# Feature-major gate and output projection in an attention and binary-feed-forward layer on 8 cores

## The chip, the cores and the metric

The program runs on the 8 cores of one Trainium2 chip, two dies of four cores. Each core computes one of the 8 sequences of the batch by itself, with all weights loaded by itself; there is no traffic between cores. The metric is the device time of one execution on the slowest core, in microseconds.

## The reference

For each sequence x of 2048 tokens by 1024 features:

```python
xn = _layernorm(x, axis=-1)
s = _L0_attn_ref(xn, in_proj_w, out_proj_w)     # 16 heads, rotary, causal window of 250
# _conn_dense(k, h) = h @ where(k, 1, -1)
h = jnp.concatenate([xn, -xn], axis=-1)
h = jax.nn.relu(s0 * _conn_dense(k0, h)) * 2    # 2048 -> 4096
h = jax.nn.relu(s1 * _conn_dense(k1, h)) * 2    # 4096 -> 4096
h = s2 * _conn_dense(k2, h)                     # 4096 -> 1024
x = x + s * _silu(h)
```

`s` is the attention's output after the projection `out_proj_w`; the three connection layers have weights of +1 and -1, held as booleans.

## The kernel before, in words

The kernel is written as lists of instructions for each engine. A small scheduler records which buffer each instruction reads and writes and derives the semaphore waits; every engine then executes its own list strictly in the order in which it was recorded. All matmuls are recorded by the helper `mm` (L339), all TensorE transposes by `transp` (L344), all loads and stores that SyncE issues by `dma` (L332). SyncE's list is one queue: a transfer that has to wait holds back all that stand behind it. Eight semaphores are shared in turn by its transfers.

The stages come one after the other on TensorE. First the layer norm, with transposes in float32 that bring xn into feature-major form (L418 to L436). Then the projections of q, k and v, and the attention, 16 x 16 small units, beneath which VectorE converts the boolean weights to bf16 and SyncE writes them to the DRAM scratch tensors w0s, w1s and w2s. Then 128 transposes of the attention's result (a_t to a_f, evicted at L703), then the output projection, then the feed-forward layers for four blocks of 512 tokens (`nt`).

The output projection (L709 to L734): eight chunks of wo, each 128 input features by 1024 output features, are loaded into one staging buffer `wo_st` and cast by ScalarE into `wo_bf` (L716), which holds all of them. The scheduler knows `wo_bf` as one buffer, so that the first matmul waits for all eight casts. For each of 16 token tiles and 2 halves of the output features, 8 matmuls with a 128-token piece of a_f as stationary operand and 512 columns of wo_bf as moving operand are summed into a PSUM bank. VectorE copies it to `s_t` (L732), which is token-major: partitions are tokens.

The feed-forward for one block is called F0, F1 and F2 here. Weights pass through three slabs of 6144 bytes a partition (768 KB in all each), used in turn by `next_slab`. Matmuls go in rounds over the output, of three PSUM banks each, with two sets of banks used in turn (`next_banks`). F0 (L779) computes 32 tiles of 128 features in rounds of 3, one w0 slab a round. F1 (L814) does the same with four w1 slabs a round. In both the slab is the stationary operand, 512 tokens are the moving one, and a slab holds only the 384 columns that the round needs (8 chunks of 128 input features, 24 matmuls).

F2 (L849) is token-major. Its eight units are (token tile `tt` of 4, half `og` of the 1024 features). A unit takes 32 matmuls with a 128-token piece of t2 as stationary and 512 columns of w2 as moving operand. In a round of three units, w2 is read whole, in 11 slabs of three chunks by 1024 columns, so that a slab has 9 matmuls; three rounds (3, 3 and 2 units) read w2 three times for each block. At the end of a round each unit passes from ScalarE (silu, L891) to VectorE (times s_t, L896; plus x, L902). The rows of x come in two buffers `xrl`, loaded at a round's start; a tile's output row block is stored when its second half is done.

The order of the blocks is fixed by L914 to L929: F0 and F1 of a block, then the rounds of F2 of that block ahead of F0 of the next.

## Time and profile before

| | us |
|---|---|
| median of 2 runs | 2811.23 |
| the two runs | 2726.64 and 2895.81 |
| profiled execution | 2722.73 |
| its span, first to last instruction, slowest core (5) | 2721.0 |
| spans of the 8 cores | 2698.5 to 2721.0 |
| TensorE busy, weight loads beside it | 1937.5, 862.5 |
| VectorE busy | 799.8 |
| ScalarE busy | 420.8 |

PE is TensorE, PEld its weight loads, DVE VectorE, ACT ScalarE, POOL GpSimd, SP SyncE and SPq its transfer issues. Lines L are those of the kernel before. "Idle before" is the time for which the engine stood still directly ahead of an instruction, and the arrow names what ended most of it. A matmul's own duration (mean 379 ns) overlaps that of its neighbours; the busy time of a group divided by its count is what one costs in a stream. The clock is the TensorE clock that was granted, 1.00 being 2.4 GHz.

### The profile page before, as it was taken

How to read it: one execution, taken by the hardware profiler on the slowest of the kernel's cores; microseconds unless marked ns; L12 is line 12 of the kernel's file. 1: busy time of each engine (PE TensorE's matmuls, PEld its weight loads, DVE VectorE, ACT ScalarE, POOL GpSimd, SP SyncE). 2: the span in 40 equal slices, each digit the busy share in tenths (PEclk: the TensorE clock that was granted, in tenths of full speed). 3: DMA queues.
4: the chain of work that ended last, by engine and by line, in shares of the span. 5: the costliest groups of instructions: out<-in, count | busy, mean ns of one | idle time of the engine just before them, and what ended most of it. 6: DMA issues, size and time to landing. Idle time of an engine off the chain costs nothing.

```text
span 2721.0 us, 39501 instructions; the slowest of 8 cores (2698.5 to 2721.0 us)
## 1 busy us (share of the span) xinstructions
PE 1937.5 (71%) x9126; PEld 862.5 (32%) x9126; DVE 799.8 (29%) x1649; ACT 420.8 (15%) x1218; POOL 67.9 (2%) x132
## 2 busy tenths in 40 slices
PE   0255575234335796999975799975899975899974
PEld 0222232111112343444432344432344422344421
DVE  0457762344445893310110211010310010310011
ACT  1320013344345791000000000000000000000000
POOL 0000000111111000000000000000000000000000
PEclk9999997555555558999997999998899998899988
DMA  4121114766665303255567555567455567555566
GB/s 159 64 84 39 39 47 147 232 225 224 238 229 169 102 2 89 82 151 155 155 191 240 168 153 151 152 214 252 141 155 152 155 216 236 154 153 152 150 221 232
DMA packets 327680, 426.48 MB, mean 157 GB/s; under 512 B 11290, under 2 KB 236828, under 8 KB 326940
## 3 DMA queue, kind: packets, MB, share of 16 engines
q1 hardware_dynamic: 309020, 365.24, 43.6%
q0 software_dynamic: 18432, 58.73, 6.6%
q8 instruction: 79, 1.29, 0.2%
q14 instruction: 149, 1.22, 0.2%
HBM read 335.84 MB, written 58.72 MB: 145 GB/s over the span
## 4 chain that ended last, share of the span: by engine, by line
PE 55%; DMA 28%; DVE 8%; issue 5%; ACT 2%; SPq 1%; DVEq 0%; POOL 0%; ACTq 0%; POOLq 0%
PE psf L339 54%; DMA slab<-w2s 9%; DMA cvA<-k 6%; DMA w1s<-cvA 4%; DVE swp L462 2%; DMA cvC<-k0b 2%; DVE T L606 1%; DVE tr L465 1%; PE psf L344 1%; DMA w0s<-cvA 1%; DMA w2s<-cvA 1%; DMA wv_st<-wv 1%; DMA wo_st<-wo 1%; DVE cvA L531 1%; DMA slab<-w0s 1%
## 5 line engine op out<-in xcount | busy, mean ns | idle before, releaser
L339 PE MATMUL psf<-t,slab 128*128 128x512 bf16 x4096 | 884.9, 379 | 0.2 <-DMA slab<-w1s 0.2
L339 PEld LDWEIGHTS psf<-t,slab 128*128 128x128 bf16 x4096 | 400.7, 98 | 483.7 <-issue 0.7
L339 PE MATMUL psf<-slab,t 128*128 128x512 bf16 x1024 | 259.7, 408 | 192.4 <-DMA slab<-w2s 192.1
L344 PE MATMUL psb<-ident_bf,Pe 128*128 128x128 bf16 x720 | 117.1, 295 | 290.9 <-ACT Pe L615 289.1
L843 DVE TENSOR_SCALAR t<-psf,s012b 128x512 bf16<-128x512 f32 x128 | 88.4, 746 | 796.1 <-PE psf L339 796.1
L339 PE MATMUL psf<-xn_f,slab 128*128 128x512 bf16 x1024 | 227.9, 386 | 36.4 <-DMA slab<-w0s 35.4
L891 ACT ACTIVATE gbuf<-psf,s012b 128x512 f32<-128x512 f32 x32 | 21.1, 686 | 1273.5 <-PE psf L339 1258.6
L339 PEld LDWEIGHTS psf<-slab,t 128*128 128x128 bf16 x1024 | 99.7, 103 | 351.9 <-issue 267.6
L615 ACT ACTIVATE Pe<-T,mneg 128x384 bf16<-128x384 f32 (+2 forms) x256 | 165.2, 645 | 278.9 <-DVE T L606 186.1
L339 PE MATMUL psf<-xn_f,wqkbf 128*128 128x512 bf16 x512 | 120.9, 381 | 86.5 <-DVE tr L465 86.5
L344 PEld LDWEIGHTS psb<-ident_bf,Pe 128*128 128x128 bf16 x720 | 57.7, 118 | 322.7 <-issue 306.0
L339 PEld LDWEIGHTS psf<-xn_f,slab 128*128 128x128 bf16 x1024 | 101.5, 99 | 162.7 <-issue 46.2
L602 DVE TENSOR_REDUCE mneg<-psf 128x1 f32<-128x384 f32 (+2 forms) x256 | 132.8, 519 | 41.9 <-PE psf L339 41.5
L896 DVE TENSOR_TENSOR pbuf<-gbuf,s_t 128x512 f32<-128x512 f32 x32 | 22.1, 690 | 414.9 <-ACT gbuf L891 414.9
L806 DVE TENSOR_SCALAR t<-psf,s012b 128x512 bf16<-128x512 f32 x128 | 88.3, 745 | 168.7 <-PE psf L339 168.7
L606 DVE TENSOR_TENSOR T<-psf,maskT 128x384 f32<-128x384 f32 (+2 forms) x256 | 133.4, 521 | 0.0
L644 ACT COPY PeT<-psb 128x384 bf16<-128x384 bf16 (+2 forms) x256 | 128.0, 500 | 0.1
L339 PE MATMUL psf<-k_f,q_f 64*128 64x384 bf16 (+2 forms) x256 | 121.4, 476 | 0.0
L531 DVE TENSOR_SCALAR cvA<-cvA 128x2048 bf16<-128x2048 bf16 (+1 forms) x96 | 57.9, 603 | 195.9 <-DMA cvA<-k 195.4
L339 PEld LDWEIGHTS psf<-xn_f,wqkbf 128*128 128x128 bf16 x512 | 46.3, 98 | 160.8 <-issue 114.7
L665 ACT ACTIVATE a_t<-psf,rec 128x64 bf16<-128x64 f32 x256 | 89.1, 348 | 0.5 <-PE psb L344 0.3
L339 PE MATMUL psf<-v_t,PeT 128*128 128x64 bf16 x720 | 84.4, 238 | 2.4 <-ACT PeT L644 0.7
(51 smaller groups left out, 883.7 us busy)
## 6 DMA issues: line engine op xcount, KB each, us to landing
slab<-w1s SPq DMA_DIRECT2D x160, 768.0 KB, 5.8
slab<-w2s SPq DMA_DIRECT2D x120, 768.0 KB, 6.4
cvA<-k POOLq DMA_DIRECT2D x64, 512.0 KB, 4.0
w1s<-cvA SPq DMA_DIRECT2D x64, 512.0 KB, 3.4
slab<-w0s SPq DMA_DIRECT2D x40, 768.0 KB, 5.5
xbuf<-x SPq DMA_DIRECT2D x16, 512.0 KB, 3.3
wqkst<-wqk SPq DMA_DIRECT2D x16, 512.0 KB, 3.2
cvA<-k0a POOLq DMA_DIRECT2D x16, 512.0 KB, 4.4
```

The source lines that it names most:

```text
L339: e.matmul(o, l, r, start=st, stop=sp),
L344: lambda e, o=out, i=inp, d=ident: e.transpose(o, i, d),
L462: sch.op("vector", lambda e, bank=bank: e.stream_shuffle(sb_swp[:], bank[:, 0:512], swmask), reads=(bb,), writes=(b_swp,), tag=f"rp_sh{m}_ ...
L465: sch.op("vector", lambda e, bank=bank, ctab=ctab, cs=cs: e.tensor_mul(sb_tr1[:], bank[:, 0:512], ctab[:, cs]), reads=(bb, b_cs), writes=( ...
L531: sch.op("vector", lambda e: e.tensor_scalar(sb_cvA[ia][:, 0:n], sb_cvA[ia][:, 0:n], 2.0, -1.0, op0=ALU.mult, op1=ALU.add), reads=(b_cvA[i ...
L602: sch.op("vector", lambda e, bank=t["bank"], slot=slot, jj0=jj0: e.reduce_max(sb_mng[:, slot:slot + 1], bank[:, jj0 * 128:384], axis=AX.X, ...
L606: sch.op("vector", lambda e, bank=t["bank"], t1s=t1s, jj0=jj0: e.tensor_add(t1s, bank[:, jj0 * 128:384], sb_mask[:, jj0 * 128:384]), reads ...
L615: sch.op("scalar", lambda e, t1s=t1s, pes=pes, slot=slot: e.activation(pes, t1s, AF.Exp, bias=sb_mng[:, slot:slot + 1], accum_out=sb_smx[: ...
L644: sch.op("scalar", lambda e, pets=pets, pbank=t["pbank"], jj0=jj0: e.copy(pets, pbank[:, jj0 * 128:384]), reads=(t["bpbank"],), writes=(b_ ...
L665: lambda e, d=dst, bank=t["bank"], slot=slot: e.activation(d, bank[:, 384:448], AF.Copy, scale=sb_rec[:, slot:slot + 1]),
L806: sch.op("vector", lambda e, d=dst2, bk=bk: e.tensor_scalar(d, psf[bk][:, 0:512], sb_sb2[:, 0:1], 0.0, op0=ALU.mult, op1=ALU.max), reads=( ...
L843: sch.op("vector", lambda e, d=dst, bk=bk: e.tensor_scalar(d, psf[bk][:, 0:512], sb_sb2[:, 1:2], 0.0, op0=ALU.mult, op1=ALU.max), reads=(b ...
```

## The change

Three things change. The output projection turns to feature-major: wo is laid out on the host as 8 blocks of 128 output features, each block holding all 1024 input features; a block is loaded and cast into the two pairs of buffers that the projections of q and k used (`wqkst`, `wqkbf`), and is the stationary operand for 512 tokens at a time. `s_t` then has features on its partitions. F2 turns likewise: 8 tiles `m3` of 128 output features, in rounds of 3, 3 and 2; w2's columns are the stationary operand and 512 tokens of t2 the moving one; each round reads only its own columns of w2, in four slabs of 8 chunks. As s*g now has features on its partitions, each product is transposed back on TensorE in four 128x128 pieces into the PSUM bank from which the silu was read, and VectorE adds each piece to the row block `outb`. Four `outb` buffers replace two `outb` and two `xrl`: at F2's start they are filled with the block's rows of x, at its end all four are stored. The slabs are declared to depend on the buffers `wqkst` and `wqkbf`, beneath which two of them lie.

```diff
-    dwo = nc.dram_tensor("wo", [8, 128, 1024], F32, kind="ExternalInput")
+    dwo = nc.dram_tensor("wo", [8, 128, 8, 128], F32, kind="ExternalInput")
...
-    for kc in range(8):
-        dma("sync", sb_wos[:], dwo.ap()[kc], writes=(b_wos,), tag=f"ldwo{kc}")
-        sch.op("scalar",
-               lambda e, kc=kc: e.copy(sb_wob[:, kc * 1024:(kc + 1) * 1024],
-                                       sb_wos[:]),
-               reads=(b_wos,), pwrites=(b_wob,), tag=f"cwo{kc}")
-    for tt in range(NTT):
-        for og in range(2):
...
+    for mo in range(8):
+        stg, bstg = sb_wqs[mo % 2], b_wqs[mo % 2]
+        wb, bwb = sb_wqb[mo % 2], b_wqb[mo % 2]
+        dma("sync", stg[:], dwo.ap()[mo], writes=(bstg,), tag=f"ldwo{mo}")
+        sch.op("scalar", lambda e, wb=wb, stg=stg: e.copy(wb[:], stg[:]),
+               reads=(bstg,), writes=(bwb,), tag=f"cwo{mo}")
+        for nt in range(4):
...
             for kc in range(8):
-                mm(bank[:, 0:512],
-                   sb_af[:, kc * 2048 + tt * 128: kc * 2048 + tt * 128 + 128],
-                   sb_wob[:, kc * 1024 + og * 512: kc * 1024 + og * 512 + 512],
+                mm(bank[:, 0:512], wb[:, kc * 128:(kc + 1) * 128],
+                   sb_af[:, kc * 2048 + nt * 512: kc * 2048 + nt * 512 + 512],
                    kc == 0, kc == 7,
...
     for i2 in range(3):
-        b_slab[i2].absorb([b_cvA[0], b_cvA[1], b_cvC[0], b_cvC[1]] + b_T1)
+        b_slab[i2].absorb([b_cvA[0], b_cvA[1], b_cvC[0], b_cvC[1],
+                           b_wqs[0], b_wqs[1], b_wqb[0], b_wqb[1]] + b_T1)
...
     def f2_round_emitters(nt):
-        units = [(tt, og) for tt in range(4) for og in range(2)]
         outs = []
+
+        def em_pre(nt=nt):
+            for j in range(4):
+                gt = nt * 4 + j
+                dma("sync", sb_ob[j][:], dx.ap()[gt * 128:(gt + 1) * 128, :],
+                    writes=(b_ob[j],), tag=f"ldxo{nt}_{j}")
+        outs.append(em_pre)
         for rnd in rounds(8, 3):
...
-                for g in rounds(32, 3):
-                    wg = len(g)
+                for g in range(4):
                     slab, bslab = next_slab()
-                    src = dw2s.ap()[g[0]:g[0] + wg, :, :].rearrange("c p f -> p c f")
+                    src = dw2s.ap()[g * 8:(g + 1) * 8, :,
+                                    rnd[0] * 128: rnd[0] * 128 + w * 128]
...
                             mm(psf[bk][:, 0:512],
-                               sb_t2[:, kc * 512 + tt * 128: kc * 512 + tt * 128 + 128],
-                               slab[:, kci * 1024 + og * 512:
-                                    kci * 1024 + og * 512 + 512],
+                               slab[:, kci * w * 128 + widx * 128:
+                                    kci * w * 128 + widx * 128 + 128],
+                               sb_t2[:, kc * 512:(kc + 1) * 512],
...
+                    for j in range(4):
+                        transp(psf[bk][:, j * 128:(j + 1) * 128],
+                               pb[:, j * 128:(j + 1) * 128], sb_idf[:],
+                               reads=(bpb, b_const),
...
+                    for j in range(4):
+                        osl = sb_ob[j][:, m3 * 128:(m3 + 1) * 128]
+                        sch.op("vector",
+                               lambda e, osl=osl, bk=bk, j=j: e.tensor_add(
+                                   osl, psf[bk][:, j * 128:(j + 1) * 128], osl),
...
+        def em_post(nt=nt):
+            for j in range(4):
+                gt = nt * 4 + j
+                dma("sync", dout.ap()[gt * 128:(gt + 1) * 128, :], sb_ob[j][:],
+                    reads=(b_ob[j],), pwrites=(b_out,), tag=f"stout{nt}_{j}")
+        outs.append(em_post)
```

The instructions move in three places. The first is SyncE's queue from the last loads of wo to the first loads of w0; `sem_tensor` is the semaphore that TensorE raises, `sem_sync_d` those of SyncE's own transfers. Before:

```order
L332 DMA wo_st<-wo 128x1024 [waits sem_sync_d5,sem_sync_d4,sem_scalar]
L332 DMA wo_st<-wo 128x1024 [waits sem_sync_d6,sem_sync_d5,sem_scalar]
L332 DMA slab_74<-w0s 128x8x384 [waits sem_gpsimd_d5,sem_gpsimd_d7,sem_vector]
L332 DMA slab_75<-w0s 128x8x384
L332 DMA slab_73<-w0s 128x8x384
```

The same place after the change:

```order
L327 DMA wqkst_54<-wo 128x1024 [waits sem_sync_d5,sem_sync_d3,sem_scalar]
L327 DMA wqkst_55<-wo 128x1024 [waits sem_sync_d6,sem_sync_d4,sem_scalar]
L327 DMA slab_72<-w0s 128x8x384 [waits sem_gpsimd_d5,sem_gpsimd_d7,sem_sync_d5,sem_sync_d6,sem_scalar,sem_vector,sem_tensor]
L327 DMA slab_73<-w0s 128x8x384
L327 DMA slab_71<-w0s 128x8x384
```

The first w0 load has gained waits, that for TensorE among them, and the two loads behind it stand still with it.

The second place is TensorE's queue where a round of F2 ends and the next begins (t_46 is t2, ident_f the identity for transposes). Before, at the end of the first round of a block:

```order
L339 MATMUL psf<-slab_73,t_46 128x512 x9
L339 MATMUL psf<-slab_74,t_46 128x512 x9
L339 MATMUL psf<-slab_75,t_46 128x512 x9
L339 MATMUL psf<-slab_73,t_46 128x512 x6
L339 MATMUL psf<-slab_74,t_46 128x512 x9
```

The same place after the change:

```order
L334 MATMUL psf<-t_46,slab_73 128x512 x24
L339 MATMUL psf<-ident_f,pbuf_76 128x128 x4
L339 MATMUL psf<-ident_f,pbuf_77 128x128 x4
L339 MATMUL psf<-ident_f,pbuf_76 128x128 x4
L334 MATMUL psf<-t_46,slab_71 128x512 x24
```

A slab has 24 matmuls where it had 9, and twelve transposes stand between the rounds, which wait for the products (pbuf).

The third place is SyncE's queue at the end of F2 of a block. Before:

```order
L332 DMA slab_74<-w2s 128x2x1024 [waits sem_sync_d2,sem_tensor]
L332 DMA out<-outb_81 128x1024 [waits sem_vector]
L332 DMA slab_75<-w0s 128x8x384 [waits sem_sync_d3,sem_tensor]
L332 DMA slab_73<-w0s 128x8x384 [waits sem_sync_d4,sem_tensor]
```

The same place after the change:

```order
L327 DMA slab_72<-w2s 128x8x256 [waits sem_sync_d2,sem_tensor]
L327 DMA out<-outb_78 128x1024 [waits sem_vector]
L327 DMA out<-outb_79 128x1024 [waits sem_sync_d6,sem_vector]
L327 DMA out<-outb_80 128x1024 [waits sem_sync_d7,sem_vector]
L327 DMA out<-outb_81 128x1024 [waits sem_sync_d0,sem_vector]
L327 DMA slab_73<-w0s 128x8x384 [waits sem_sync_d3,sem_tensor]
```

Four stores, each waiting for VectorE's last adds, now stand ahead of the next block's first w0 load, where one stood.

## Rows read from the trace of the kernel before

**Rows 1.** The page: busy time of the engines, and the chain by line.

```profile
PE 1937.5 (71%) x9126; PEld 862.5 (32%) x9126; DVE 799.8 (29%) x1649; ACT 420.8 (15%) x1218; POOL 67.9 (2%) x132
...
PE psf L339 54%; DMA slab<-w2s 9%; DMA cvA<-k 6%; DMA w1s<-cvA 4%; DVE swp L462 2%; DMA cvC<-k0b 2%; DVE T L606 1%; DVE tr L465 1%; PE psf L344 1%; DMA w0s<-cvA 1%; DMA w2s<-cvA 1%; DMA wv_st<-wv 1%; DMA wo_st<-wo 1%; DVE cvA L531 1%; DMA slab<-w0s 1%
```

**Rows 2.** Groups by line: shapes, count | busy us, mean ns | idle before, releaser.

```profile
L339 PE MATMUL psf<-t,slab 128*128 128x512 bf16 x4096 | 884.9, 379 | 0.2 <-DMA slab<-w1s 0.2
...
L339 PE MATMUL psf<-slab,t 128*128 128x512 bf16 x1024 | 259.7, 408 | 192.4 <-DMA slab<-w2s 192.1
```

**Rows 3.** Table by stretch: length, engines' busy us (instructions), clock, DMA share, GB/s.

```profile
1391.30:1517.00 125.70, 65.07 (x258) 25.11 (x257) 12.22 (x18) 6.57 (x9) 0.00 (x0) 0.84 0.69 226
...
2601.30:2721.00 119.70, 65.83 (x257) 25.29 (x255) 12.30 (x18) 5.28 (x8) 0.00 (x0) 0.84 0.69 227
sum 492.70, PE 257.78 PEld 98.81 DVE 47.71 ACT 22.42 POOL 0.00; mean PE 64.45 PEld 24.70 DVE 11.93 ACT 5.60 POOL 0.00
```

**Rows 4.** Timeline around the output projection: start us, us, instruction, count [idle before].

```profile
1019.89 1.03 ACT L716 CAST wo_bf<-wo_st 128x1024 bf16<-128x1024 f32 x1
...
1034.73 0.61 PE L344 MATMUL psb<-ident_bf,a_t 128*128 128x128 bf16 x8 [0.74 <-DVE a_f L703]
...
1054.62 1.04 ACT L716 CAST wo_bf<-wo_st 128x1024 bf16<-128x1024 f32 x1 [6.34 <-DMA wo_st<-wo]
...
1055.81 57.77 PE L339 MATMUL psf<-wo_bf,a_f 128*128 128x512 bf16 x256 [20.47 <-ACT wo_bf L716]
...
1114.52 3.83 PE L339 MATMUL psf<-xn_f,slab 128*128 128x512 bf16 x17 [0.94 <-DVE s_t L732]
```

**Rows 5.** The page's transfers: count, KB each, median us from issue to landing.

```profile
slab<-w0s SPq DMA_DIRECT2D x40, 768.0 KB, 5.5
...
wo_st<-wo SPq DMA_DIRECT2D x8, 512.0 KB, 3.2
```

**Rows 6.** Timeline from the second block's last F2 matmul to the third block's F0.

```profile
1904.75 2.32 PE L339 MATMUL psf<-slab,t 128*128 128x512 bf16 x10 [1.12 <-DMA slab<-w2s]
...
1907.74 0.69 DVE L896 TENSOR_TENSOR pbuf<-gbuf,s_t 128x512 f32<-128x512 f32 x1 [36.01 <-ACT gbuf L891]
...
1911.02 0.35 SPq L332 DMA_DIRECT2D out<-outb  x1
1911.76 4.07 SPq L332 DMA_DIRECT2D slab<-w0s  x3
1919.60 5.65 PE L339 MATMUL psf<-xn_f,slab 128*128 128x512 bf16 x15 [12.53 <-DMA slab<-w0s]
```

**Rows 7.** Timeline in the layer norm: scaled rows, their eight transposes, the first eviction.

```profile
91.30 0.75 DVE L416 TENSOR_SCALAR xbuf<-xbuf,lnst 128x1024 f32<-128x1024 f32 x1 [1.05 <-ACT lnst L414]
...
92.31 1.94 PE L344 MATMUL psf<-ident_f,xbuf 128*128 128x128 f32 x8 [4.04 <-DVE xbuf L416]
93.49 0.59 ACT L431 CAST xn_f<-psf 128x512 bf16<-128x512 f32 x1 [2.29 <-PE psf L344]
```

**Rows 8.** Groups by line and shape: the smallest adds with a PSUM operand.

```profile
L606 DVE TENSOR_TENSOR T<-psf,maskT 128x128 f32<-128x128 f32 x16 | 4.5, 278 | 0.0
```

**Rows 9.** Table by stretch, as rows 3: layer norm, attention, two in F2.

```profile
110.00:130.00 20.00, 7.12 (x31) 5.60 (x29) 10.49 (x18) 10.01 (x22) 0.00 (x0) 1.00 0.26 85
1000.00:1017.00 17.00, 16.62 (x103) 7.52 (x101) 16.79 (x44) 17.00 (x60) 0.00 (x0) 0.50 0.01 2
1428.00:1434.00 6.00, 0.04 (x1) 0.07 (x2) 0.00 (x0) 0.00 (x0) 0.00 (x0) 0.50 0.91 288
...
1437.00:1440.00 3.00, 3.00 (x10) 1.08 (x9) 0.00 (x0) 0.00 (x0) 0.00 (x0) 0.58 0.16 27
```

**Rows 10.** Timeline of the program's end.

```profile
2711.53 2.33 PE L339 MATMUL psf<-slab,t 128*128 128x512 bf16 x10 [0.54 <-DMA slab<-w2s]
...
2717.80 0.35 SPq L332 DMA_DIRECT2D out<-outb  x1
```

More of the change, by code:

```diff
@@ L277, in build_nc @@
     sb_pb = [r4(f"pbuf{i}", [128, 512], F32, 22528 + i * 2048) for i in range(2)]
-    sb_ob = [r4(f"outb{i}", [128, 1024], F32, 26624 + i * 4096) for i in range(2)]
-    sb_xr = [r4(f"xrl{i}", [128, 1024], F32, 34816 + i * 4096) for i in range(2)]
+    sb_ob = [r4(f"outb{i}", [128, 1024], F32, 26624 + i * 4096) for i in range(4)]
     psf = [nc.alloc_psum_tensor(f"psf{i}", [128, 512], F32) for i in range(6)]
@@ L325, in build_nc @@
     b_pb = [B(f"pb{i}") for i in range(2)]
-    b_ob = [B(f"ob{i}") for i in range(2)]
-    b_xr = [B(f"xr{i}") for i in range(2)]
+    b_ob = [B(f"ob{i}") for i in range(4)]
     b_out = B("out_dram")
@@ L719, in build_nc @@
-    for tt in range(NTT):
-        for og in range(2):
-            bank = psf[(tt * 2 + og) % 4]
-            bb = b_psf[(tt * 2 + og) % 4]
+    for c8 in range(8):
+        b_st[c8].absorb([b_q[c8], b_k[c8]])
+    for mo in range(8):
[5 more added lines that the diff above has]
+        for nt in range(4):
+            bank = psf[(mo * 4 + nt) % 4]
+            bb = b_psf[(mo * 4 + nt) % 4]
@@ L736, in build_nc @@
     if "s_t" in ddbg:
-        dma("sync", ddbg["s_t"].ap(), sb_st[:], reads=tuple(b_st), pwrites=(b_dbg,), tag="dbg_s")
+        dma("sync", ddbg["s_t"].ap(), sb_st[:], reads=tuple(b_st[:8]), pwrites=(b_dbg,), tag="dbg_s")
     if "w0s" in ddbg:
@@ L871, in em @@
-                    for kci in range(wg):
-                        kc = g[0] + kci
-                        for widx, u in enumerate(rnd):
-                            tt, og = units[u]
+                        reads=tuple(b_w2s[g * 8:(g + 1) * 8]), writes=(bslab,),
+                        tag=f"f2ld{nt}_{rnd[0]}_{g}")
+                    for kci in range(8):
+                        kc = g * 8 + kci
+                        for widx, m3 in enumerate(rnd):
                             bk = banks[widx]
@@ L974, in _prep @@
     wv = np.ascontiguousarray(win[2048:].T.reshape(8, 128, 1024))
-    wo = np.ascontiguousarray(wout.T.reshape(8, 128, 1024))
+    wo = np.ascontiguousarray(
+        wout.T.reshape(8, 128, 8, 128).transpose(2, 1, 0, 3))
     k0 = np.ascontiguousarray(np.asarray(L0_ffn_k0)).view(np.uint8)
```

72 lines of the change are left out of this document (24 added, 48 removed).

## The prediction

> **What bounds the kernel now.** I read the page's totals and chain first, then the groups of instructions, then a table by stage, then the timeline at the few places where TensorE stands still. TensorE is busy 71% of the span, and the chain of work that ended last names two things only for the second half of the program: the matmuls of L339 (54%) and the transfer slab<-w2s (9%) [rows 1]. The groups say where these two stand against each other. The 4096 matmuls of the second connection layer (psf<-t,slab, "F1" below) take 884.9 us and waited 0.2 us in all; the 1024 of the third layer (psf<-slab,t, "F2") take 259.7 us and waited 192.4 us, 192.1 of it for w2 slabs [rows 2]. So F1 shows what a matmul stage costs when its slabs arrive in time, 884.9 / 4096 = 0.216 us a matmul, and F2 is the same stage held up by its own loads. The reader should see from [rows 3] how long F2 lasts: the four stretches from F1's last matmul to the next stage's first (the last one to the span's end) are 125.7 to 119.7 us, 492.7 us together, with PE busy about half of each and the core's transfers at some 227 GB/s. Outside F2 one more wait counts: before the output projection TensorE stood 20.5 us until the eighth cast of wo, while the transposes before it were done at 1035.3 [rows 4]. VectorE and ScalarE have room throughout the second half; they matter only where TensorE will wait for them.
>
> **Output projection.** Before, all 8 chunks of wo pass through one staging buffer, load then cast then load, and the first matmul needs all of them. After, the first group needs one 128-column block of wo, whose cast is free to run as soon as ScalarE has finished attention (its first wo cast stands at 1019.9), since two blocks can be loaded before that. The matmuls can then follow the last transposes at 1035.4 and not at 1055.8: 20.5 us less. Later blocks are hidden: a block has 32 matmuls, 6.9 us, against a load of 3.2 us [rows 5] and a cast of 1.04 [rows 4], with two buffers. The count of matmuls (256), of casts (8) and of evictions (32) stays. There is a second, smaller part. After an idle stretch matmuls run at the lower clock for a while: in [rows 6] the 15 matmuls after a 12.5 us wait take 5.65 us, where 15 x 0.216 = 3.24 us would do, so a cold start costs 2.4 us. With the wait gone, this start is warm: another -2.4. Bounds: -20.5 (start stays cold) to -22.9; I take -22.9.
>
> **First w0 load.** The staging buffers now lie under the slabs, so the three slabs must wait until the projection's last matmul has read its weights. Before, that load was issued at 1049 beneath the projection, and its first matmul waited 0.9 us, for an eviction [rows 4]. Now it is issued at the projection's end and nothing covers it: a w0 slab lands 5.5 us after its issue [rows 5], so PE stands about 5.7 us, 4.8 more than before, and the clock probably falls: +2.4. I take +7.2; bounds +4.8 (no fall) and +9.5 (a landing of 7.8 us as at 1911.76 in [rows 6], and the fall).
>
> **F2, its matmuls.** Each round used to load all of w2 (11 slabs a round, 33 a stretch, three passes over 8 MB). Now a round loads only the columns it multiplies, in the shape that F1 uses, and a stretch has 12 slabs. A slab carries 24 matmuls where it carried 9, 5.2 us of work per 768 KB, exactly F1's ratio, and F1 waited 0.2 us over 4096 matmuls. I therefore price the 256 matmuls of a stretch at F1's 0.216 us: 55.3 us, with no wait inside a round.
>
> **F2, the new chain at each round's end.** The product s*g is now in feature order, so each of the round's units (3, 3 and 2 in a stretch) is transposed on TensorE in four 128x128 float32 pieces, and VectorE adds these one by one to the x rows. TensorE's queue has the transposes ahead of the next round's matmuls, and VectorE's queue has the adds of one unit ahead of the product of the next: units go one after the other, and TensorE waits through them. Take E as the end of the round's last matmul. The trace has each link. Product one starts 0.67 us after E (1907.74 against 1904.75 + 2.32) and takes 0.69 [rows 6]. A float32 transpose group starts 0.26 us after the VectorE instruction that it waits for, and its fourth result is used 1.18 us after the start; eight of them last 1.94 us, so they follow each other by 0.217 us [rows 7]. Four adds of 128x128 with a PSUM operand at 278 ns each [rows 8], overlapping a little as neighbours do, make 0.9 us. One unit is 0.69 + 0.26 + 1.18 + 0.9 = 3.03 us. With three units the third product starts at E + 6.73, its transposes at E + 7.68, and the next matmul at E + 8.55: a gap of 8.6 us, twice a stretch, 17.2 us. Nothing hides it, as PE has no other work queued. Bound below 8.0 (adds fully overlapped), above 12.7 (see the clock, below).
>
> **F2, its ends.** At the start, the four x loads (2 MB) go into SP's queue after F1's last w1 slab and ahead of the first w2 slab. In F1's last round a slab has 16 matmuls, 3.45 us, so PE has 10.4 us of work left when w1's last slab, the x rows and the w2 slab (3.4 MB) are called for. At the 288 GB/s of [rows 9] that is 11.8 us, and 2.8 us more for the part of a landing that is not bytes (5.5 less 0.79 MB / 288): a wait of 4.2 us at worst by this sum. Before, with two x loads, the same sum gives 0.6 and less was seen. I take 3, bounds 0 and 6.
>
> At the end, the last round has two units: its second transposes end near E + 5.5, the adds run from E + 5.8 to E + 6.7, and the four stores leave SP at E + 6.2 to E + 8.4, 0.74 us apart as store and load are in [rows 6]. Behind them stands the next w0 load, at E + 9.2 (before: 1911.76, E + 4.7). Before, 7.84 us passed from there to the first matmul with one store ahead, against 5.5 for the median w0 slab, so a store of 0.5 MB ahead costs up to 2.3 us. If the four stores cost nothing, the matmul comes at E + 14.7; if their 2.1 MB go first at 288 GB/s, at E + 6.2 + 7.3 + 5.5 = E + 19.0. I take E + 18, as the row with one store shows the dearer case. The Trainium skill ("DMA: Bandwidth & Descriptors", section "Queues, rings and completion order") says that each DMA engine consumes a ring's descriptors in order, which speaks for the later end; by it the sum is 1 us a stretch longer, and by the opposite 3.3 us shorter. At the program's end, where the store was issued 3.9 us after E and the span ended 3.2 us later [rows 10], the four stores end between E + 8.4 + 3.2 = 11.6 and E + 6.2 + 7.3 + 3.2 = 16.7; I take E + 14.
>
> **Sum.** A stretch: 3 + 55.3 + 17.2 + 18 = 93.5, three times; the last 3 + 55.3 + 17.2 + 14 = 89.5. Together 370.0 against 492.7: -122.7. With -22.9 and +7.2 the change is -138.4 us. The profiled execution took 2722.7 us (span 2721.0 and 1.7 around it), so 2584.3. That execution stands at the lower of the two runs shown (2726.6) and 3.1% under their median, which is only the middle between 2726.6 and 2895.8; my time is for an execution like the profiled one. About 2%, 54 us, is what a measurement of this kernel can tell from no change, so faster means under some 2668.
>
> **Rivals.** First, the clock falls in the gaps. In F2 now, PE stood idle for 12 to 14 us between rounds and came back at 0.50 of full speed, 1.2 GHz [rows 9]. If the new gaps do the same, two of the three transpose groups in a gap run at half speed (8 x 0.21 = 1.7 us) and the next round starts cold (2.4): 4.1 us for each of 8 gaps, 33 us, hence 2617. Against it: in the layer norm PE had bursts of eight such transposes with idle stretches of about 4 us between, 7.12 us busy in 20, and the granted clock stayed 1.00 [rows 9]; the new gap has a burst of about 1 us in every 3, the same share, and shorter idle stretches. The Trainium skill ("TensorE: Matmul & The Clock Gate", section "HAM oscillation — how this bites in real kernels") tells of a kernel that fell back to the low clock at every tile because its bursts stood between waits; that is this rival, the layer norm's rows speak against it here. Chance 0.22.
>
> Second, on the other side: the clock falls at the first gap and stays low through F2. The attention stage shows that a low clock can last: 0.50 in 1000 to 1017 with PE busy 16.62 of 17 us [rows 9]. Each F2 matmul would take 512 columns at 1.2 GHz, 0.427 us: 256 x 0.211 = 54 us more a stretch, 216 in all, 33 more in the gaps: 2833, slower by 4%. The gain is used up once 138.4 / 0.211 = 656 of F2's 1024 matmuls run low. Against it, each cold start in F2 recovered while the matmuls ran (0.58 on the way in 1437 to 1440, [rows 9]). Chance 0.03.
>
> Third, the transfers gathered at a stage's ends take the dear bound everywhere: 3 us more at each start, 2 at each end, about 20 us, so 2604. Chance 0.10.
>
> Fourth, the change doesn't do what it says: the narrower rows (768 bytes, where they were 2 KB) make w2 slabs so slow that F2 stays bound by them and the time within 2%. F1 reads rows of the same width at the rate it needs, so I give this and anything unseen 0.05. My own case has 0.60.
>
> **The numbers.** All low bounds together: 3 x 86 + 82.9 for the stretches (no start wait, gaps of 8.0, ends at 14.7 and 11.6), -22.9 and +4.8, give 2722.7 - 170 = 2553. All high bounds: 3 x 106.5 + 103.2 (wait 6, gaps with the clock's 4 us, ends at 20 and 16.7), -20.5 and +9.5, give 2642. The range 2553 to 2642 holds my case, the first and the third rival. Faster by over 2%: the own case, these two, less a little: 0.91. Within 2%: 0.05. Slower: 0.04.
>
> **What would show it.** Right: idle for w2 falls from 192 us to under 20; the w2 loads are 48 and not 132; a gap of 8 to 9 us in the middle of each F2 with three transpose groups about 3 us apart; granted clock near 1.00 there; a first projection matmul right after the last transposes, and a wait of about 6 us before the first w0 matmul. Wrong: F2's matmuls above 0.22 us each, a granted clock of 0.5 beyond the start of a round, or a wait for w0 after F2 of more than 20 us.

## The result and the profile after

| | before | after |
|---|---|---|
| median, us | 2729.31 (10 runs, 2716.87 to 2936.04) | 2631.02 (11 runs, 2601.64 to 2834.23) |
| ratio, 95% interval | | 0.9593 [0.9548, 0.9638] |
| profiled execution, us | 2722.73 | 2624.75 |
| last transposes of attention to the end, mean of 8 cores, us | 1677.9 (1673.8 to 1685.7) | 1568.4 (1559.3 to 1579.9) |

The kernel became faster by 4.1%, 111 us by the ratio, which leaves out the executions in which the cores of a die ran at a lower clock (the tops of both ranges are such); by the two medians it is 98 us. The forecast was 2584 us (2553 to 2642) and 138 us saved; the median lies in the range, in its upper half. The last row of the table is read from the timelines of all 8 cores, and it is the measure used below: the change works behind the attention, whose end has nearly the same mean before and after (1030.4 and 1031.7 us), while on the cores of this one execution it lay between 1009.0 and 1045.7 (before: 1020.2 to 1036.7). The slowest core decides the time, so that this spread enters it; in the profiles of the experiments below, which all have the change, it is between 15 and 39 us wide. On this measure the change saves 109.5 us.

The page of the kernel after, totals, chain by line, groups and transfers (columns as in [rows 1, 2, 5]; `mm` is now L334, `transp` L339 and `dma` L327):

```profile
PE 1947.0 (74%) x9254; PEld 885.6 (34%) x9254; DVE 805.2 (31%) x1745; ACT 420.4 (16%) x1218; POOL 68.3 (3%) x132
...
PE psf L334 60%; DMA cvA<-k 7%; DMA w1s<-cvA 4%; PE psf L339 2%; DVE T L601 2%; DVE swp L457 2%; DMA slab<-w2s 2%; DMA cvC<-k0b 2%; DVE tr L460 1%; DMA slab<-w0s 1%; DMA wv_st<-wv 1%; DVE cvA L526 1%; DMA out<-outb 1%; DMA w2s<-cvA 1%; DVE pbuf L885 1%
...
L334 PE MATMUL psf<-t,slab 128*128 128x512 bf16 x5120 | 1130.4, 384 | 17.4 <-DMA slab<-w2s 15.8
...
L334 PE MATMUL psf<-xn_f,slab 128*128 128x512 bf16 x1024 | 229.0, 388 | 60.2 <-DMA slab<-w0s 60.2
...
slab<-w2s SPq DMA_DIRECT2D x32, 768.0 KB, 6.4
```

F1 and F2 have one form now and stand in one row of 5120. Its wait for w2 is 15.8 us, where F2 waited 192.1 [rows 2], and the share of slab<-w2s in the chain fell from 9% to 2% [rows 1]. New in the chain are out<-outb and pbuf. The wait for w0 is 60.2 us over four blocks. The same table by stretch as [rows 3], F1's last matmul to the next stage's first, on the slowest core (7):

```profile
1385.27:1489.86 104.59, 66.58 (x290) 30.64 (x290) 13.44 (x42) 6.46 (x9) 0.00 (x0) 0.84 0.37 116
...
2528.60:2623.20 94.60, 67.47 (x289) 30.66 (x288) 13.44 (x42) 5.17 (x8) 0.00 (x0) 0.85 0.32 105
sum 401.54, PE 268.75 PEld 122.68 DVE 53.87 ACT 21.99 POOL 0.00; mean PE 67.19 PEld 30.67 DVE 13.47 ACT 5.50 POOL 0.00
```

492.7 us became 401.5 here (mean of the 8 cores: 488.0 and 391.6), the transfers fell from 226 to some 113 GB/s, and still PE is busy for only two thirds of a stretch: 269 of 401 us. The rest is no longer the transfers' rate. One stretch in its pieces, first the gap behind the first round, by the timeline of core 7 (columns as in [rows 4]):

```profile
1391.05 22.34 PE L334 MATMUL psf<-t,slab 128*128 128x512 bf16 x96 [5.77 <-DMA slab<-w2s]
...
1413.04 1.28 ACT L880 ACT_TABLE_LOAD   x1 [327.20 <-PE psf L334]
...
1415.12 0.69 DVE L885 TENSOR_TENSOR pbuf<-gbuf,s_t 128x512 f32<-128x512 f32 x1 [28.54 <-ACT gbuf L880]
...
1415.96 0.63 PE L339 MATMUL psf<-ident_f,pbuf 128*128 128x128 f32 x4 [2.57 <-DVE pbuf L885]
...
1416.70 0.88 DVE L899 TENSOR_TENSOR outb<-psf,outb 128x128 f32<-128x128 f32 x4 [0.88 <-PE psf L339]
1417.50 0.68 DVE L885 TENSOR_TENSOR pbuf<-gbuf,s_t 128x512 f32<-128x512 f32 x1
...
1418.32 1.09 PE L339 MATMUL psf<-ident_f,pbuf 128*128 128x128 f32 x4 [1.73 <-DVE pbuf L885]
...
1421.15 1.09 PE L339 MATMUL psf<-ident_f,pbuf 128*128 128x128 f32 x4 [1.74 <-DVE pbuf L885]
...
1422.03 3.24 PE L334 MATMUL psf<-t,slab 128*128 128x512 bf16 x8
```

The chain of product, transposes and adds stands as the prediction wrote it: one unit starts 2.4 or 2.8 us after the other, and the next round's matmuls come 8.6 us after 1413.39. (1.3 us of this is a table load of ScalarE that only the first block has; the first gaps of the other blocks take 7.1 to 7.4 us in the mean.) But the same four transposes take 0.63 us first and 1.09 us later, and the next round begins with eight matmuls in 3.24 us, 0.41 us each. The table by stretch says why (clock ahead of the DMA share):

```profile
1418.30:1422.00 3.70, 1.94 (x8) 1.56 (x9) 1.48 (x5) 0.00 (x0) 0.00 (x0) 0.50 0.02 4
1422.00:1425.30 3.30, 3.30 (x11) 1.25 (x9) 0.88 (x4) 0.00 (x0) 0.00 (x0) 0.58 0.00 0
1425.30:1443.00 17.70, 17.70 (x83) 8.02 (x82) 0.00 (x0) 0.00 (x0) 0.00 (x0) 1.00 0.34 104
```

The granted clock was 0.50, 1.2 GHz, behind the first transposes and came back only in the next round. The end of F2, by the chain of the same core (start, us, what):

```profile
1472.66 2.67 DMA out<-outb
...
1475.44 2.67 DMA out<-outb
...
1478.23 3.24 DMA out<-outb
...
1482.81 6.91 DMA slab<-w0s
...
1489.86 5.16 PE psf L334 x16
```

Each store starts only when the one before it has landed, 2.7 to 3.2 us each, and the w0 load stands behind all of them: 17.7 us in which PE does nothing. The projection and its end, by the timeline:

```profile
1042.65 0.61 PE L339 MATMUL psb<-ident_bf,a_t 128*128 128x128 bf16 x8 [0.74 <-DVE a_f L698]
...
1043.10 3.19 PE L334 MATMUL psf<-a_f,wqkbf 128*128 128x512 bf16 x14
```

```profile
1098.60 4.49 SPq L327 DMA_DIRECT2D slab<-w0s  x3
...
1106.76 1.86 PE L334 MATMUL psf<-xn_f,slab 128*128 128x512 bf16 x4 [8.25 <-DMA slab<-w0s]
```

The first matmul follows the transposes without a wait, where 20.47 us stood [rows 4], and 14 matmuls in 3.19 us are warm. The w0 load is issued at the projection's end, and here PE waits 8.25 us for it (mean of the 8 cores 6.5).

### The profile page after: what moved, and what is told of

It is laid out like the page before. It is cut to its first block, busy times and chain, and to the rows that moved or that the text cites. A ratio compares the mean times of both kernels' runs of the same rounds, so it can differ in the third digit from the quotient of the medians.

```text
span 2623.2 us, 40112 instructions; the slowest of 8 cores (2574.2 to 2623.2 us)
## 1 busy us (share of the span) xinstructions
PE 1947.0 (74%) x9254; PEld 885.6 (34%) x9254; DVE 805.2 (31%) x1745; ACT 420.4 (16%) x1218; POOL 68.3 (3%) x132
## 4 chain that ended last, share of the span: by engine, by line
PE 63%; DMA 20%; DVE 9%; issue 5%; ACT 2%; DVEq 0%; SPq 0%; POOL 0%; ACTq 0%; POOLq 0%
PE psf L334 60%; DMA cvA<-k 7%; DMA w1s<-cvA 4%; PE psf L339 2%; DVE T L601 2%; DVE swp L457 2%; DMA slab<-w2s 2%; DMA cvC<-k0b 2%; DVE tr L460 1%; DMA slab<-w0s 1%; DMA wv_st<-wv 1%; DVE cvA L526 1%; DMA out<-outb 1%; DMA w2s<-cvA 1%; DVE pbuf L885 1%
## 5 line engine op out<-in xcount | busy, mean ns | idle before, releaser
L334 PE MATMUL psf<-t,slab 128*128 128x512 bf16 x5120 | 1130.4, 384 | 17.4 <-DMA slab<-w2s 15.8
L334 PEld LDWEIGHTS psf<-t,slab 128*128 128x128 bf16 x5120 | 506.9, 99 | 637.9 <-issue 49.2
L339 PE MATMUL psb<-ident_bf,Pe 128*128 128x128 bf16 x720 | 117.3, 295 | 300.5 <-ACT Pe L610 298.7
L334 PE MATMUL psf<-xn_f,slab 128*128 128x512 bf16 x1024 | 229.0, 388 | 60.2 <-DMA slab<-w0s 60.2
L334 PE MATMUL psf<-xn_f,wqkbf 128*128 128x512 bf16 x512 | 121.6, 382 | 86.3 <-DVE tr L460 86.3
L339 PEld LDWEIGHTS psb<-ident_bf,Pe 128*128 128x128 bf16 x720 | 57.8, 118 | 332.2 <-issue 315.9
L334 PEld LDWEIGHTS psf<-xn_f,slab 128*128 128x128 bf16 x1024 | 101.7, 100 | 186.7 <-issue 71.0
L334 PE MATMUL psf<-k_f,q_f 64*128 64x384 bf16 (+2 forms) x256 | 121.5, 476 | 0.0
L334 PEld LDWEIGHTS psf<-xn_f,wqkbf 128*128 128x128 bf16 x512 | 46.5, 98 | 161.2 <-issue 115.2
L334 PE MATMUL psf<-v_t,PeT 128*128 128x64 bf16 x720 | 84.5, 238 | 2.3 <-ACT PeT L639 0.7
L339 PE MATMUL psf<-ident_f,xbuf 128*128 128x128 f32 x128 | 31.0, 423 | 62.8 <-DVE xbuf L411 62.8
L334 PEld LDWEIGHTS psf<-v_t,PeT 128*128 128x128 bf16 x720 | 45.5, 117 | 82.8 <-issue 82.7
```

The source lines that it names most:

```text
L334: e.matmul(o, l, r, start=st, stop=sp),
L339: lambda e, o=out, i=inp, d=ident: e.transpose(o, i, d),
```

## The experiments

All start from the kernel after the change and undo or mend one of its parts. "Behind attention" is the time from the last transposes to the end, mean of 8 cores; after: 1568.4. It comes from one profiled execution of each kernel, whose cores can lie 20 us apart and more, so that a difference of some 10 us rests on the pieces measured inside. The ratios rest on three to five executions of each; unchained's is the least certain (three, from 2589.91 to 2626.59 us).

| kernel | behind attention, us | ratio to before, 95% |
|---|---|---|
| after | 1568.4 | 0.9593 [0.9548, 0.9638] |
| opwait | 1578.8 | 0.9657 [0.9590, 0.9723] |
| slabdeps | 1558.6 | 0.9574 [0.9524, 0.9625] |
| heater | 1553.1 | 0.9498 [0.9455, 0.9540] |
| unchained | 1550.4 | 0.9539 [0.9409, 0.9668] |
| xearly | 1549.2 | 0.9480 [0.9435, 0.9525] |
| w0first | 1515.4 | 0.9386 [0.9332, 0.9440] |
| defer | 1512.2 | 0.9401 [0.9325, 0.9478] |
| best | 1409.3 | 0.8984 [0.8934, 0.9034] |

**opwait**: the old wait ahead of the projection, alone.

```diff
-        dma("sync", stg[:], dwo.ap()[mo], writes=(bstg,), tag=f"ldwo{mo}")
-        sch.op("scalar", lambda e, wb=wb, stg=stg: e.copy(wb[:], stg[:]),
-               reads=(bstg,), writes=(bwb,), tag=f"cwo{mo}")
+        dma("sync", sb_wos[:], dwo.ap()[mo], writes=(b_wos,), tag=f"ldwo{mo}")
+        sch.op("scalar",
+               lambda e, mo=mo: e.copy(sb_wob[:, mo * 1024:(mo + 1) * 1024],
+                                       sb_wos[:]),
+               reads=(b_wos,), pwrites=(b_wob,), tag=f"cwo{mo}")
+    for mo in range(8):
+        wb, bwb = sb_wob[:, mo * 1024:(mo + 1) * 1024], b_wob
```

> Edit: the kernel after the change, but the output projection again has one staging buffer and one buffer of eight casts that is waited for as a whole; the slabs lie free of the staging then, so the first w0 load runs beneath the projection. Theory: the first term of the sum, alone: TensorE stands 20.5 us ahead of the projection and starts it cold (57.8 us and not 55.4), and the first w0 wait of 6.5 and F0's cold start of 2 go: 20.5 + 2.4 - 6.5 - 2 = 14 us longer, of the time from the last transposes of the attention to the end; the time 2645. Rival: attention's end, not the casts, sets the projection's start, so that the wait comes out below 5 us and the time at 2631 or, with the w0 wait gone, at 2623.

The timeline of its slowest core (7) at the projection:

```profile
1026.28 0.61 PE L343 MATMUL psb<-ident_bf,a_t 128*128 128x128 bf16 x8 [0.74 <-DVE a_f L702]
...
1047.12 58.12 PE L338 MATMUL psf<-a_f,wo_bf 128*128 128x512 bf16 x256 [20.24 <-ACT wo_bf L715]
```

The wait is back: 20.24 us here and 19.0 in the mean of the 8 cores, and the 256 matmuls take 57.3 us in the mean and not 55.4. The w0 wait fell to 0.94. The stretch grew by 10.4 us, not 14: 19.0 + 1.9 against 6.5 - 0.9 + 2 is 13.3, and the other 3 us lie in the waits of the later blocks, which vary from run to run by as much. The first term of the sum holds; the rival, which put the wait below 5 us, falls. Read from the other side, opwait has the old wait and the new F2, and is 99.1 us faster behind attention than the kernel before: the turn of F2 is most of the gain. No run undoes that turn alone. The times alone (0.9657 and 0.9593) can't tell the two kernels apart.

**slabdeps**: each slab waits only for the staging that lies under it.

```diff
-        b_slab[i2].absorb([b_cvA[0], b_cvA[1], b_cvC[0], b_cvC[1],
-                           b_wqs[0], b_wqs[1], b_wqb[0], b_wqb[1]] + b_T1)
+        b_slab[i2].absorb([b_cvA[0], b_cvA[1], b_cvC[0], b_cvC[1]] + b_T1)
+    b_slab[1].absorb([b_wqs[0]])
+    b_slab[2].absorb([b_wqs[1], b_wqb[0]])
...
-    slab_i = [0]
+    slab_i = [2]
```

> Edit: each slab depends only on the staging buffers that lie under it, and the first w0 load takes a slab with no live buffer beneath. Theory: the 6.5 us that TensorE stands before the first w0 matmul (mean of the 8 cores) come from the load being held until the projection's last matmul; with the load free to run beneath the projection the wait falls to 1 us or less, and the F0 stage that follows starts warm (57.4 to about 55.5 us). From the projection's start to the program's end 1568.5 becomes 1560 to 1562; the time 2631 becomes about 2623, which is less than the cores' spread. Rival: the load is held by something else (the conversion of w0, the traffic of wo), then the wait stays at 5 to 7 us and the stretch at 1568.

The timeline of its slowest core (1):

```profile
1080.81 19.27 SPq L327 DMA_DIRECT2D slab<-w0s  x3
...
1107.49 2.75 PE L334 MATMUL psf<-xn_f,slab 128*128 128x512 bf16 x12 [0.94 <-DVE s_t L723]
```

The load is issued 26.7 us ahead of its use, and the wait is 0.94 us on all 8 cores, for the eviction as in [rows 4]; the F0 behind it takes 55.4 us and not 57.3. Behind attention it is 9.8 us fewer, 7.5 of them this wait and this cold start. The wait was made by the dependency, as the second term said.

**unchained**: each store has its own entry in the scheduler's list of buffers, so that it no longer waits for the store before it.

```diff
-    b_out = B("out_dram")
+    b_outs = [B(f"out_dram{t}") for t in range(16)]
...
-                    reads=(b_ob[j],), pwrites=(b_out,), tag=f"stout{nt}_{j}")
+                    reads=(b_ob[j],), pwrites=(b_outs[nt * 4 + j],),
+                    tag=f"stout{nt}_{j}")
```

> Each of the 16 stores names an output buffer of its own, so that none waits for the store ahead of it; all else is the changed kernel. Theory (the four stores at F2's end leave one behind the other's landing, since all name one output buffer): from the first store's issue to the w0 load's issue 10.2 us becomes about 3 (four issues 0.74 apart), the w0 matmul comes 14 to 18 us after F2's last matmul and not 20.9, the end of the program 12 to 14 us after its last F2 matmul and not 16.4; 10 to 25 us less in all. Rival (the 2 MB ahead in the rings set it, whatever the issue): w0 is issued early but lands late, 12 us or more after its issue, the distance stays 19 to 21 us, the time within 6 us of the changed kernel.

The timeline of its slowest core (2) at the first block's end; F2's last matmul ended at 1463.36:

```profile
1468.62 2.89 SPq L327 DMA_DIRECT2D out<-outb  x4
1472.40 3.69 SPq L327 DMA_DIRECT2D slab<-w0s  x3
1478.76 4.45 PE L334 MATMUL psf<-xn_f,slab 128*128 128x512 bf16 x12 [10.63 <-DMA slab<-w0s]
```

The four stores leave in 2.89 us, where 9.26 had passed, and from F2's last matmul to the first w0 matmul it is 16.0 us in the mean of 24 block ends, where it was 20.9; the program's end is 12.1 us and was 16.4. Behind attention 18.0 us fewer. So the chain of stores cost 5 us an end. What is left is the w0 load. In the mean of the 24 ends it is issued 9.1 us after F2's last matmul, where it was 14.9, and from its issue to its first use it takes 6.9 us, where it took 6.0 with three of the stores landed. So four stores directly ahead in the queue cost the load some 0.9 us, and waiting for them had cost 5.8.

**w0first**: the four stores are issued behind the first three w0 loads of the next block.

```diff
-        for em in pending_f2:
+        for em in pending_f2[:-1]:
             em()
-        for em in f0_round_emitters(nt):
+        for i, em in enumerate(f0_round_emitters(nt)):
             em()
+            if i == 2 and pending_f2:
+                pending_f2[-1]()
```

> The four stores of a block are issued behind the first three w0 loads of the next block and not ahead of them; the stores still wait for one another. Theory (the 20.9 us from F2's last matmul to the first w0 matmul is the queue: the w0 load stands behind stores that wait for the last adds): the w0 slabs land under F2, what is left is the two units' chain of 5 to 6 us, and F0 starts warm: 15 us and some 2 of clock less, three times, 45 to 55 us in all. Rival (the stores only move: they hold the queue for 10 us, and F0's fourth slab is late): F0 waits 5 us or more inside, the gain is 15 to 30 us.

The timeline of its slowest core (4), first block's end:

```profile
1449.90 7.27 SPq L327 DMA_DIRECT2D slab<-w0s  x3
...
1460.88 0.63 PE L339 MATMUL psf<-ident_f,pbuf 128*128 128x128 f32 x4 [1.74 <-DVE pbuf L885]
1461.34 15.70 PE L334 MATMUL psf<-xn_f,slab 128*128 128x512 bf16 x71
1461.99 9.19 SPq L327 DMA_DIRECT2D out<-outb  x4
```

The loads run under F2's last matmuls, F0's first matmul follows the last transposes directly, and 71 matmuls in 15.70 us are warm. 20.9 us became 4.5. But three slabs carry only these first 72 matmuls, and the fourth w0 load stands behind the stores, which are still chained (9.19 us). Core 0 at the third block's end:

```profile
2164.34 35.35 SPq L327 DMA_DIRECT2D slab<-w0s  x8
2171.50 28.82 PE L334 MATMUL psf<-xn_f,slab 128*128 128x512 bf16 x125 [2.70 <-DMA slab<-w0s]
```

At the fourth slab TensorE waits 0.9 us in the mean of the 24 ends, and 2.7 at most, so that F0 takes 57.0 us there, where it took 57.6 and would take 55.4 warm. An end gained 16.4 + 0.6 = 17.0 us, and behind attention it is 53.0 us fewer. The rival was right on the place of the wait and wrong on its size (5 us or more).

**xearly**: the four x loads are issued in the fifth round of F1.

```diff
+            if rnd[0] == 12:
+                for j in range(4):
+                    gt = nt * 4 + j
+                    dma("sync", sb_ob[j][:], dx.ap()[gt * 128:(gt + 1) * 128, :],
+                        writes=(b_ob[j],), tag=f"ldxo{nt}_{j}")
...
-        outs.append(em_pre)
```

> The four x loads of a block are issued in the fifth round of F1 and not behind its last w1 slab; all else is the changed kernel. Theory (the wait of 2.9 us at F2's start is the x rows' 2 MB ahead of the first w2 slab): it falls under 0.3 us, the last w1 slabs are not late either, 10 to 16 us less in all. Rival (the last F1 round's short slabs give the w2 load too little lead, x rows or not): 2 us or more stay, the time within 5 us of the changed kernel.

The groups by line of its slowest core (1):

```profile
L334 PE MATMUL psf<-t,slab 128*128 128x512 bf16 x5120 | 1123.3, 383 | 1.5 <-DMA slab<-w1s 1.5
```

The wait of 17.4 us is down to 1.5, none of it for w2, and F2's first round runs on from F1 warm, 20.9 us where it took 22.1 in the mean: 19.2 us fewer behind attention, with the smallest spread of all (1547 to 1552). That is more than the 10 to 16 us expected, which had left out this cold start. The x rows were the start wait, of which one block's mean was 2.9 us.

**heater**: 20 matmuls whose result nobody reads (identity times t2, into idle banks) stand in each gap between rounds, ahead of the transposes.

```diff
+                    if w == 3:
+                        ho = 3 - banks[0]
+                        for hi in range(6 if widx == 0 else 7):
+                            mm(psf[ho][:, 0:512], sb_idb[:], sb_t2[:, 0:512],
+                               True, True, reads=(b_const, b_t2[0]),
+                               writes=(b_psf[ho],), tag=f"heat{nt}_{m3}_{hi}")
```

> In the gaps behind the two three-unit rounds of F2, 6, 7 and 7 matmuls (128x512, identity times t2, results never read) stand ahead of the three groups of transposes and fill the time in which TensorE waited; all else is the changed kernel. Theory (the clock falls in the gap because TensorE stands idle there, and the last transposes and the start of the next round run at 1.2 GHz): with 160 matmuls more the gaps stay near 7 us, all transposes of a unit take 0.63 us and none 1.09, the second round falls from 22.6 to 20.8 us and the third from 15.8 to 14.0: 12 to 20 us less. Rival (the rounds are longer for another reason: late slabs, or weights that follow a float32 transpose): rounds stay at 22 and 15.7, the time is the same or up to 10 us longer.

The timeline and the table by stretch of its slowest core (7), second block:

```profile
1792.03 0.63 PE L339 MATMUL psf<-ident_f,pbuf 128*128 128x128 f32 x4 [0.22 <-DVE pbuf L885]
1792.50 1.67 PE L334 MATMUL psf<-t,ident_bf 128*128 128x512 bf16 x7
...
1794.39 0.63 PE L339 MATMUL psf<-ident_f,pbuf 128*128 128x128 f32 x4 [0.22 <-DVE pbuf L885]
1794.86 5.34 PE L334 MATMUL psf<-t,slab 128*128 128x512 bf16 x24
```

```profile
1788.20:1794.80 6.60, 6.15 (x33) 3.07 (x32) 3.65 (x11) 1.79 (x3) 0.00 (x0) 1.00 0.42 121
1794.80:1815.80 21.00, 21.00 (x101) 9.56 (x99) 0.98 (x4) 0.39 (x1) 0.00 (x0) 1.00 0.29 89
```

The chain of the gap is as long as ever, but the clock stays at 1.00 and every transpose group in the gaps takes 0.63 us. The gaps shrink from 7.7 and 7.1 us to 6.9 and 6.5, and the rounds behind them, 22.6 and 15.8 in the mean before, are 20.88 and 13.98 us on all 8 cores and in all 4 blocks, without exception: 32 matmuls more take 6.90 us more, 0.216 each. So what made F2's rounds longer than F1's price was the clock, not the loads, which are the same here. 160 matmuls more, and 15.3 us fewer.

**defer**: the transposes and adds of a three-unit round stand behind the first, second and third slab of the next round.

```diff
+                    if deferred:
+                        deferred.pop(0)()
...
+                if w == 3:
+                    ep_a(0, rnd[0])
+                    ep_a(1, rnd[1])
+
+                    def hook0():
+                        ep_b(0, rnd[0])
+                        ep_a(2, rnd[2])
+                    deferred.extend([hook0, lambda: ep_b(1, rnd[1]),
+                                     lambda: ep_b(2, rnd[2])])
```

Here `ep_a` is silu and product of a unit, `ep_b` its transposes and adds.

> Edit: in the two rounds of three units, the transposes of a unit and its adds are recorded behind the first, second and third slab of the next round, where the product is ready long before; the last round is as it was. Theory: the gaps (7.7 and 7.1 us) are waits of TensorE on VectorE's chain and nothing else, and the cold rounds behind them follow from them. Then the gaps become three transpose groups of 0.63 us each (1.9 us in a round), the second and third round fall from 22.6 and 15.8 us to the 20.9 and 14.0 of a warm clock: (14.8 - 3.8) + 1.7 + 1.8 = 14.5 us a stretch, 58 in all: projection start to end 1568.5 to about 1510, the time 2631 to about 2573. Rival 1: the cold rounds come from the transposes themselves or from F2's loads, not from the gaps: then only the 11 us of the gaps go, 44 us, and the time is about 2587. Rival 2: the deferred transposes meet a new wait on the product or on the PSUM banks: waits over 1 us in the middle of a round, and less than 30 us gained.

The timeline of core 0, second block:

```profile
1727.00 27.66 PE L334 MATMUL psf<-t,slab 128*128 128x512 bf16 x120 [3.19 <-DMA slab<-w2s]
...
1754.50 0.60 PE L339 MATMUL psf<-ident_f,pbuf 128*128 128x128 f32 x4
```

The first round runs on into the second (120 matmuls in one piece), a deferred transpose group takes 0.6 us and waits for nothing, and the second and third round no longer start cold (the first still does, behind its wait of 3.19 us). Behind attention 56.2 us fewer; in this profile TensorE ran slower on cores 4 and 5 in the last block (0.235 us a matmul on core 5), and on the four cores of the first die the difference is 60.6 (1566.1 to 1505.5). 58 was expected if the cold rounds belong to the gaps, 44 if not.

**best**: unchained, xearly, w0first, slabdeps and defer together, the last round's transposes deferred into F0's first round too.

> Edit: all of them together: separate store buffers, x rows loaded under the last round of F1, stores behind the first w0 loads of the next block, transposes and adds of every round deferred into the next stage, and slabs that wait only for what lies under them. If the gains add: 8 us for the first w0 load, 19 for the x rows, 58 for the deferred transposes, for the three ends inside the program 20.9 down to 1.3 us of transposes and F0 warm, 3 x 21 = 63, and 4 at the last end: 152 us, projection start to end 1568.5 to about 1416, the time 2631 to about 2480 (2465 to 2500). By the matmuls alone it can't be below 55.4 + 4 x 1536 x 0.216 = 1383. Rival: the waits stand in for each other (the loads of a stage are the next limit when TensorE no longer pauses), then waits for slabs appear in F0 and F2 and the time stays above 2510.

The page of best, the totals, the clock in 40 slices and two groups:

```profile
PE 1907.9 (78%) x9254; PEld 877.1 (36%) x9254; DVE 805.2 (33%) x1745; ACT 420.8 (17%) x1218; POOL 68.0 (3%) x132
...
PEclk9999999555555555599999999999999999999999
...
L334 PE MATMUL psf<-t,slab 128*128 128x512 bf16 x5120 | 1111.9, 379 | 2.7 <-DMA slab<-w1s 2.6
...
L334 PE MATMUL psf<-xn_f,slab 128*128 128x512 bf16 x1024 | 222.8, 379 | 0.9 <-DVE s_t L723 0.9
```

2458.75 us in the median (7 runs, 2437.82 to 2523.89), 10.2% under the kernel before by the ratio. The time lies below the 2465 to 2500 that were expected. Behind attention it is 1409.3 us, where 1416 was forecast; the waits did not stand in for one another. TensorE waits 3.6 us in all on these two groups, where it waited 77.6 in the kernel after, and the clock's row shows no dip behind the attention (a slice is 61 us; finer, three of the 8 cores have one dip of 3.4 us each in the feed-forward layers). 1111.9 / 5120 is 0.217 us a matmul, F1's price of [rows 2], now for F2 too.

## Why the prediction was right, and where its steps failed

The sign and the range were right, and so was the mechanism behind most of the gain: F2's slabs arrive in time, the projection starts at once, and the first w0 load loses its cover. But the case that was given 0.60, with 2584 us, is not the one that came: the clock fell in the gaps, as the first rival had it, and the ends took longer than their dear bound. The range reached 2642 because it took in the rivals, and the median lies 11 us under that end. One sign that was named for being right failed, a clock near 1.00 in the gaps (0.50), and two that were named for being wrong showed: F2's matmuls cost 60.5 / 256 = 0.236 us each, over 0.22, and 20.9 us pass from F2's last matmul to the first of w0, where more than 20 was named. All terms against what was measured, mean of the 8 cores:

| term | predicted, us | measured, us |
|---|---|---|
| projection: wait and cold start | -20.5 - 2.4 | -19.0 - 2.2 |
| first w0 load: wait and cold start | +4.8 + 2.4 | +5.6 + 1.9 |
| a stretch: start wait | 3 | 2.9 |
| matmuls of the three rounds | 55.3 | 60.5 (22.1 + 22.6 + 15.8) |
| two gaps | 17.2 | 14.8 (7.7 + 7.1) |
| F2's last matmul to the next stage; to the end | 18; 14 | 20.9; 16.4 |
| four stretches | 370.0 | 391.6 |
| all | -138.4 | -109.5 |

The 28.9 us that are missing: 21.6 in the stretches, 4.7 because the stretches of before were 488.0 in the mean and 492.7 on the one core from which the sum was made, the rest in the small terms.

**The matmuls of F2.** The step "I therefore price the 256 matmuls of a stretch at F1's 0.216 us" was right on the transfers: no round waited for a slab in its middle. It missed 5.2 us a stretch: against the 20.88, 20.88 and 13.98 us of warm rounds (heater), 3.5 for the cold starts behind the two gaps, 1.2 for the one behind the start wait, and 0.4 since the last matmul of each round has no neighbour to overlap with. The same text priced such a start at 2.4 us elsewhere. The first rival said just this, with a chance of 0.22, and it took place in part, at some 19 of its 33 us: 4 x 3.5 in the rounds and 4 x 1.3 in the gaps, by which heater's are shorter. heater shows it with the clock held up and the loads as they were, and defer from the other side.

**The evidence against that rival.** The step that failed is "the granted clock stayed 1.00 [rows 9]" for the layer norm. The column said so, but the durations did not. Groups by line of the kernel after, layer norm and F2, the same transpose:

```profile
L339 PE MATMUL psf<-ident_f,xbuf 128*128 128x128 f32 x128 | 31.0, 423 | 62.8 <-DVE xbuf L411 62.8
L339 PE MATMUL psf<-ident_f,pbuf 128*128 128x128 f32 x128 | 24.9, 328 | 53.4 <-DVE pbuf L885 53.4
```

In the layer norm one costs 31.0 / 128 = 0.242 us, in F2 0.195 in the mean of warm and cold, and in a warm group 0.63 / 4 = 0.16. Eight in 1.94 us [rows 7] is the price of the low clock: the four cold ones of F2 take 1.09. The four more cost (1.94 - 1.09) / 4 = 0.21 us each, where a warm group has four in 0.63 us. What follows the layer norm settles it. The table by stretch of the kernel before, core 5, for the matmuls of the q and k projections alone (PE, PEld and ACT busy, clock, DMA share, GB/s):

```profile
174.20:176.60 2.40, 2.37 (x6) 0.91 (x6) 0.65 (x2) 1.00 0.10 22
176.90:179.30 2.40, 2.40 (x13) 1.10 (x12) 0.00 (x0) 1.00 0.48 174
```

In 2.4 us there are first 6 matmuls of 512 columns and then 13, and the column shows 1.00 for both: the trace's first record of the clock on this core begins at 176.6 us, and a stretch without a record reads 1.00. So the layer norm ran at 1.2 GHz under a column that showed 1.00, and spoke for the rival. The Trainium skill ("TensorE: Matmul & The Clock Gate", section "HAM oscillation — how this bites in real kernels") describes a kernel that falls back at each tile because its bursts stand between waits; the trace agrees, with 0.50 in the gap and 0.58 at the next round's start.

**The gaps.** The chain was right, unit by unit. A unit measured 2.4 us warm and 2.8 cold for the 3.03 of the sum, mostly since the 1.18 us for the transposes was taken from [rows 7], the low clock's price. That error, 9.7 us over four stretches in the other direction, hid half of the cold starts: luck, and not a sound bound. The first block's first gap also has 1.3 us for a table load of ScalarE (1413.04 above) that no step named; its 8.6 us agree with the forecast's 8.55 by chance.

**The ends.** The step "the four stores leave SP at E + 6.2 to E + 8.4, 0.74 us apart" failed. On core 7, where F2's last matmul ended at E = 1467.39, they left between E + 5.3 and E + 14.2, since all write one DRAM tensor that the scheduler knows as one buffer; the order rows ahead of the prediction show it, `out<-outb_79 [waits sem_sync_d6,sem_vector]`, and were read for VectorE alone. The w0 load left at E + 15.4 and not E + 9.2 (mean of the 24 ends: E + 14.9). A second error went against the first: from the load's issue to the matmul the sum took 18 - 9.2 = 8.8 us, for stores whose bytes go ahead of it; it was 6.0 in the mean, with three of them landed, and 6.9 in unchained with all four directly ahead. Together they left the term at 20.9, above its dear bound of 19.0 (the sum of the high bounds took 20, which the working does not give). So the third rival's size came out at the ends, but not for its reason. For E + 18 the prediction leaned on the dear bound, beside the rule of the Trainium skill ("DMA: Bandwidth & Descriptors", section "Queues, rings and completion order") that a ring's descriptors are consumed in order. No delay of that size shows: unchained, where no store waits for another, comes to 16.0, 1.3 above the cheap bound of 14.7 and 3.0 below the dear one. Its stores left 1.0 us earlier than the sum has them, so that the dear bound is 18.0 there and still 2.0 away. Whether what is left of the delay comes from the order in the queue or from the stores' bytes in flight beside the load is not shown.

**Projection and w0.** Both held, by opwait and slabdeps, each to within 2 us.

## What to carry to other kernels

When a stage is freed from its transfers, look at once for what follows it in every queue: here 159 us more lay in waits and in the cold starts behind them, many of which the change itself had added, and all of them went by narrower dependencies and by issuing things in another order (transposes a slab later, loads ahead of stores, x rows a stage earlier), with no work taken away. Price a burst that stands between waits at the low clock unless durations, not only the clock column, show otherwise; and read every semaphore that a queued transfer waits for, since a store that waits for a store holds back the loads behind it.

## What the runs showed of the hardware that was not expected

- The granted clock of the profile reads 1.00 ahead of the trace's first record of it (176.6 us on core 5 before the change), where the durations are those of 1.2 GHz: in the layer norm 0.242 us a transpose, against 0.16 warm.
- Work without a use can make a kernel faster: 160 matmuls more, 4.8 us of them in each of 8 gaps, and 15.3 us less behind attention.
- The clock fell within a gap that had one transpose group every 2.4 us: the first group was warm (0.63 us) in 61 of the 64 gaps of the 8 cores, and the third took 1.08 or 1.09 in all 64.
- Four stores of 512 KB directly ahead of a load in one queue delayed it by some 0.9 us (6.9 us from issue to first use, against 6.0 with three of them landed; means of 24), while a chain of them, each waiting for the last, took 2.7 to 3.2 us a store.
